# Pair sums of the key scores: from one-hot products on TensorE to rows spread through DRAM and added

### Which function is being tuned?

```python
sim = einsum('pbnhd,pkhd->pbnhk', q, pk_keys)        # two sets of 64 scores
scores, idx = top_k(sim, 16)
index = idx[0][..., :, None] + 64 * idx[1][..., None, :]
score = scores[0][..., :, None] + scores[1][..., None, :]
final_scores, pk_idx = top_k(score, 16)              # 16 of 256 pair sums
final_scores = softmax(final_scores)
# the weighted sums of 16 rows out of 4096 of keys_table and values_table follow
```

### Which lines change?

The pair sums are no longer made on TensorE. The scores, lowered by the best one and shifted, are transposed once per turn, copied to SBUF and stored to a DRAM scratch of 128 rows x 512 tokens. DMA reads them back spread over the partitions: `first` holds the two rows of scores that a partition needs for all tiles (0.5 MB), `second` one row for each pair of tiles (four batches of 1 MB). One instruction adds them for two tiles at once (128x1024): POOL for 14 of 16 pairs of tiles, VectorE for pairs 3 and 10. ScalarE and VectorE also work on two tiles at once, with the exponential now in PSUM. Every key tile takes one plain f32 product; the high and low halves of weights and table are gone. The candidate sums and the threshold move from POOL to VectorE, and the ranking runs two turns ahead.

```diff
-AHEAD = 3
 LAG = 4
-RING = 6
-GROUP, SPLIT = 4, 3
+RING = 4
+TWINS = JT // 2
+BY_VECTOR = (3, 10)
+BATCH_OF = 4
+A_ROWS = NK
...
         @block.sync
         def _(sp):
-            for hd in range(2, H):
+            def store(n):
+
+                j = n % 2
+                sp.wait_ge(s["abcopy"], n + 1)
...
+                sp.dma_start(rows_d[j], abt[:]).then_inc(s["stored"], 16)
+
+            def fetch_first(n):
+
+                j = n % 2
+                sp.wait_ge(s["stored"], 16 * (n + 1))
...
+                src = rows_d[j, 0:A_ROWS].rearrange("(i h) t -> i (h t)", h=2)
+                sp.dma_start(first[:, j].rearrange("p h t -> p (h t)"),
+                             src.unsqueeze(1).broadcast_to([NK // 2, 4, 2 * S])).then_inc(first_in[j], 16)
+
+            def fetch_second(n, i):
+
+                if n:
+                    sp.wait_ge(s["added_z"], pooled_before(n - 1, BATCH_OF * (i + 1)))
...
+                at = slice(BATCH_OF * i, BATCH_OF * (i + 1))
+                src = rows_d[n % 2, A_ROWS:].rearrange("(s q) t -> s q t", s=4)[:, at].rearrange("s q t -> s (q t)")
+                sp.dma_start(second[:, at].rearrange("p q t -> p (q t)"),
+                             src.unsqueeze(0).broadcast_to([NK // 2, 4, BATCH_OF * S])).then_inc(second_in[i], 16)
...
+            for n in range(N):
+                store(n)
+                fetch_first(n)
+                for i in range(BATCHES):
+                    fetch_second(n, i)
+                if n % B == B - 1 and 2 <= n // B + 1 < H:
+                    fetch_table(n // B + 1)
...
         @block.gpsimd
...
-            def low_weights(g):
-
-                high_ready(pool, g)
-                r = g % RING
-                G.tensor_tensor(wlow[:, r, :], wt[:, r, :], whigh[:, r, :].bitcast(F32), ALU.subtract).then_inc(s["wlow"], 1)
...
+            def sum_pair(n, x):
+
+                g = n * TWINS + x
...
+                if g >= RING:
+                    pool.wait_ge(s["weight"], g - RING + 1)
+                G.tensor_tensor(zpool[:, x % RING], first[:, n % 2], second[:, x].unsqueeze(1).broadcast_to([P, 2, S]), ALU.add).then_inc(s["added_z"], 1)
+
             for n in range(N):
...
+                for x in range(TWINS):
+                    if x not in BY_VECTOR:
+                        sum_pair(n, x)
...
         @block.tensor
...
-            def pair_scores(g):
...
-                T.matmul(Z[jp % 4][:], sel[:, jp // (JT // 4) % 2, jp % (JT // 4), :], pieces[:, n % 2, jp // (JT // 4), :],
-                         start=True, stop=True).then_inc(s["zready"], 1)
...
+            def product(g):
...
+                if jp % 2 == 0:
+                    pe.wait_ge(s["weight"], x + 1)
+                T.matmul(KV[:], table[:, hd % 2, jp, :], wt[:, x % RING, jp % 2], start=jp == 0,
+                         stop=jp == JT - 1).then_inc(s["product"], 1)
...
+                    if jp == TURN_AT and n + 1 < N:
+                        turn_fin(n + 1)
...
         @block.scalar
...
-            def high_weights(g):
-                act.wait_ge(s["weight"], g + 1)
-                A.activation(whigh[:, g % RING, :], wt[:, g % RING, :], ACT.Copy).then_inc(s["whigh"], 1)
+            def copy_turned(n):
+
+                act.wait_ge(s["abturned"], n + 1)
...
+                A.activation(abt[:], SC[:], ACT.Copy).then_inc(s["abcopy"], 1)
+
+            def exps(x):
...
+                if x >= 2:
+                    act.wait_ge(s["weight"], x - 1)
+                A.activation(k["twin"][x % 2][:], zpool[:, i % RING], ACT.Exp).then_inc(s["exp"], 1)
...
+                        if jp == ABT_AT:
+                            copy_turned(n + 1)
...
         @block.vector
...
-            def table_high(hd, q):
...
-                V.tensor_copy(high, raw).then_inc(s["thigh"], 1)
-
-            def table_low(hd, q):
...
-                V.tensor_tensor(low, raw, high.bitcast(F32), ALU.subtract).then_inc(s["tlow"], 1)
-
...
+            def weights(x):
+
+                n, i = x // TWINS, x % TWINS
+                e.wait_ge(s["exp"], x + 1)
+                if x >= RING:
+                    e.wait_ge(s["product"], 2 * (x - RING) + 2)
+                V.scalar_tensor_tensor(wt[:, x % RING].rearrange("p h t -> p (h t)"), zpool[:, i % RING].rearrange("p h t -> p (h t)"), -SHIFT,
+                                       k["twin"][x % 2][:].rearrange("p h t -> p (h t)"), ALU.is_ge, ALU.mult).then_inc(s["weight"], 1)
+
+            def sum_pair(n, x):
...
+                V.tensor_tensor(zpool[:, x % RING], first[:, n % 2], second[:, x].unsqueeze(1).broadcast_to([P, 2, S]), ALU.add).then_inc(s["summed"], 1)
...
+                    if jp % 2 == 0:
+                        weights((n * JT + jp) // 2)
+                    elif jp // 2 + 3 in BY_VECTOR:
+                        sum_pair(n, jp // 2 + 3)
```

More of the change, by code:

```diff
@@ L129, in sb @@
             return scope.enter_context(nc.sbuf_tensor(name, shape, dt))
-        bank = [ctx.enter_context(nc.psum_tensor(f"bank{i}", [P, 512], F32)) for i in range(8)]
+        twin = [ctx.enter_context(nc.psum_tensor(f"bank_twin{i}", [P, 2, 512], F32)) for i in range(2)]
+        bank = [twin[i // 2][:, i % 2] for i in range(4)]
+        bank += [ctx.enter_context(nc.psum_tensor(f"bank{i}", [P, 512], F32)) for i in range(4, 8)]
         k = {
             "bank": bank,
+            "twin": twin,
             "h": sb("h", [P, NT, D]),
@@ L838, in sem @@
             return c.enter_context(nc.semaphore(f"k_{name}"))
-        table, thigh, tlow, sel, ident16 = t["table"], t["thigh"], t["tlow"], t["sel"], t["ident16"]
+        table = t["table"]
         cmask, selz, identb = t["cmask"], t["selz"], k["identb"]
[L842 to L848, removed]
+        fin = sb("fin", [P, S])
+        abt = sb("abt", [P, S])
+        first = sb("first", [P, 2, 2, S])
+        second = sb("second", [P, TWINS, S])
+        zpool = sb("zpool", [P, RING, 2, S])
+        wt = sb("w", [P, RING, 2, S])
+        ss = sb("ss", [P, TT, 2, NK])
         rest = sb("rest", [P, TT, 2, NK])
@@ L872, in memory_turns @@
         s = {x: sem(x) for x in (
[L873 to L876, removed]
+            "xturned", "xhigh", "xlow", "zpieces", "zinv", "pool", "scores", "sscopy",
+            "tops", "zexp", "fin", "abturned", "abcopy", "added_z", "exp", "weight",
+            "product", "kvcopy", "qready", "qcopy", "zrow", "zrcopy", "zbcast", "kready", "vproj", "vready",
+            "sim", "peaked", "prob", "probt", "ptcopy", "attout", "added", "dve",
+            "stored", "second_in0", "second_in1", "second_in2", "second_in3", "first_in0", "first_in1", "summed")}
+        first_in = (s["first_in0"], s["first_in1"])
+        second_in = (s["second_in0"], s["second_in1"], s["second_in2"], s["second_in3"])
         block = c.enter_context(nc.Block())
@@ L914, in table_split_before, with pooled_before @@
[L914 to L922, removed]
+            return Z[it], (KV, SC)[it % 2], (X, Y)[it % 2], zpool[:, it, 0], wt[:, it, 0]
+        def pooled_before(n, x):
+            return n * (TWINS - len(BY_VECTOR)) + sum(1 for y in range(x) if y not in BY_VECTOR)
@@ L968, in inverse_pieces @@
                 G.tensor_copy(zp[:, j, 2], zleft[:, 1]).then_inc(s["zpieces"], 1)
-            def low_weights(g):
-                high_ready(pool, g)
-                r = g % RING
-                G.tensor_tensor(wlow[:, r, :], wt[:, r, :], whigh[:, r, :].bitcast(F32), ALU.subtract).then_inc(s["wlow"], 1)
[L976 to L980, removed]
-            for n in range(N):
[L982 to L987, removed]
-                        if jp == 27:
-                            inverse_pieces(n + 1)
-                    if split(jp):
-                        low_weights(n * JT + jp)
+            def sum_pair(n, x):
+                g = n * TWINS + x
+                if x == 0:
+                    pool.wait_ge(first_in[n % 2], 16 * (n // 2 + 1))
+                pool.wait_ge(second_in[x // BATCH_OF], 16 * (n + 1))
+                if g >= RING:
+                    pool.wait_ge(s["weight"], g - RING + 1)
+                G.tensor_tensor(zpool[:, x % RING], first[:, n % 2], second[:, x].unsqueeze(1).broadcast_to([P, 2, S]), ALU.add).then_inc(s["added_z"], 1)
+            for n in range(N):
+                for x in range(TWINS):
+                    if x not in BY_VECTOR:
+                        sum_pair(n, x)
+                    if x == 2 and n == 0:
+                        inverse_pieces(0)
+                    if x == 13 and n + 1 < N:
+                        inverse_pieces(n + 1)
         @block.tensor
@@ L1000, in scores @@
                 if n and i == 0:
-                    pe.wait_ge(s["pieces"], 2 * n)
+                    pe.wait_ge(s["abcopy"], n)
                 to, at = SC[:, x * P:(x + 1) * P], slice(b * S + x * P, b * S + (x + 1) * P)
@@ L1008, in scores @@
                     last.then_inc(s["scores"], 1)
-            def turn_pieces(n, r):
```

(219 more changed lines are left out.)

196 lines of the change are left out of this document (55 added, 141 removed).

### What does the profiler show before the change?

One profiled execution on the slowest core, in us unless ns is written; L12 is line 12 of the kernel. 1 busy time (PEld: TensorE's weight loads), 2 busy tenths in 40 slices (PEclk: granted clock), 3 DMA queues, 4 the chain that ended last, 5 costly groups with the idle time before them and its releaser, 6 DMA issues. The chain is left out here.

```text
span 793.6 us, 14384 instructions; the slowest of 8 cores (790.0 to 793.6 us)
## 1 busy us (share of the span) xinstructions
PE 758.8 (96%) x4150; PEld 527.1 (66%) x4150; DVE 693.0 (87%) x2015; ACT 657.8 (83%) x1352; POOL 598.3 (75%) x694
## 2 busy tenths in 40 slices
PE   7987889999999999999999999999999999999887
PEld 6936556766666767676766666766676767677564
DVE  6886799999999999999999999999999998675565
ACT  6632789998999999999999999999999999985554
POOL 0642599897888888888888888889898988873710
PEclk9999899999999999999999999999999999999999
DMA  8300000020002000200020002000100000000000
GB/s 233 116 1 1 1 1 0 1 107 1 2 1 107 1 1 2 106 2 1 2 95 12 2 1 81 28 1 1 70 38 1 1 1 1 1 1 1 1 2 13
DMA packets 5079, 20.64 MB, mean 26 GB/s; under 512 B 2577, under 2 KB 3160, under 8 KB 3946
## 3 DMA queue, kind: packets, MB, share of 16 engines
q1 hardware_dynamic: 5002, 19.73, 7.2%
HBM read 19.46 MB, written 0.26 MB: 25 GB/s over the span
## 5 line engine op out<-in xcount | busy, mean ns | idle before, releaser
L974 POOL TENSOR_TENSOR k_wlow<-k_w,k_whigh 128x512 fp32r<-128x512 f32 x384 | 495.6, 1314 | 77.0 <-ACT k_whigh L1263 76.9
L1453 DVE SCALAR_TENSOR_TENSOR k_w<-bank,k_ew 128x512 f32<-128x512 f32 x512 | 345.8, 680 | 27.5 <-PE bank L1060 11.9
L1259 ACT ACTIVATE k_ew<-bank 128x512 f32<-128x512 f32 x512 | 302.6, 603 | 13.9 <-PE bank L1029 12.8
L1263 ACT ACTIVATE k_whigh<-k_w 128x512 fp32r<-128x512 f32 x384 | 244.5, 637 | 36.0 <-DVE k_w L1453 34.2
L1052 PE MATMUL bank<-k_whigh,k_thigh 128*128 128x512 f32 x384 | 216.0, 562 | 2.9 <-ACT k_kvs L1275 2.9
L1029 PE MATMUL bank<-k_pieces,k_sel 128*128 128x512 f16 x512 | 197.0, 386 | 4.0 <-DVE k_w L1453 3.6
L1060 PE MATMUL bank<-k_wlow,k_thigh 128*128 128x512 f32 x384 | 154.8, 403 | 0.0
L1057 PE MATMUL bank<-k_whigh,k_tlow 128*128 128x512 f32 x384 | 154.2, 401 | 0.0
L1055 PE MATMUL bank<-k_w,k_table 128*128 128x512 f32 x256 | 133.3, 603 | 0.0
L1029 PEld LDWEIGHTS bank<-k_pieces,k_sel 128*128 128x128 f16 x512 | 53.7, 105 | 85.1 <-issue 49.5
L1052 PEld LDWEIGHTS bank<-k_whigh,k_thigh 128*128 128x128 f32 x384 | 74.8, 195 | 25.3 <-issue 16.7
(11 more groups left out here) (306 smaller groups left out, 1092.0 us busy)
## 6 DMA issues: line engine op xcount, KB each, us to landing
k_table<-in_table SPq DMA_DIRECT2D x8, 2048.0 KB, 8.6
k_sel<-in_pair_sel SPq DMA_DIRECT2D x1, 512.0 KB
wtab<-in_w_tables SPq DMA_DIRECT2D x1, 288.0 KB, 3.2
bxcx<-in_ssm_bc SPq DMA_DIRECT2D x1, 256.0 KB, 4.0
wk<-in_wq_pk_keys SPq DMA_DIRECT2D x1, 256.0 KB, 5.3
e_w<-in_w SPq DMA_DIRECT2D x1, 256.0 KB
e_pick<-in_expert_pairs SPq DMA_DIRECT2D x1, 256.0 KB
out<-h SPq DMA_DIRECT2D x2, 128.0 KB, 2.0
```

The costliest lines, as they stand in the source:

```text
L974: G.tensor_tensor(wlow[:, r, :], wt[:, r, :], whigh[:, r, :].bitcast(F32), ALU.subtract).then_inc(s["wlow"], 1)
L1259: A.activation(ew[:, g % 4, :], Z[g % 4][:], ACT.Exp).then_inc(s["exp"], 1)
L1263: A.activation(whigh[:, g % RING, :], wt[:, g % RING, :], ACT.Copy).then_inc(s["whigh"], 1)
L1453: V.scalar_tensor_tensor(wt[:, g % RING, :], Z[g % 4][:], -SHIFT, ew[:, g % 4, :], ALU.is_ge, ALU.mult).then_inc(s["weight"], 1)
```

### What were the times without the change?

| what | value |
|---|---|
| time, median of 3 runs | 797.17 us (796.81 to 797.79) |
| span of the profiled execution, slowest core | 793.6 us (cores: 790.0 to 793.6) |
| busy over the span: TensorE, VectorE, ScalarE, POOL | 758.8, 693.0, 657.8, 598.3 us |
| busy from 400 to 483 us: TensorE, VectorE, ScalarE, POOL | 82.4, 79.1, 75.8, 72.1 us |
| granted TensorE clock, 400 to 483 us | 1.00 |
| DMA, 8 table loads of 2048 KB among it | 20.64 MB, 26 GB/s over the span |
| first pair scores of turn 0 | 83.9 us |

### What was predicted before the run?

TensorE, POOL and VectorE, each near 37 us a turn, were to interlock at 38.3 us, saving 22 us over 16 turns; with about 8 us added ahead of turn 0, 797 - 22 + 8 = 783 us, range 762 to 808.

### What happened to the run time?

Run time went up by 14.1%.

The changed kernel takes 909.08 us (median of 4 runs, 903.14 to 913.36) against 796.99 us: a ratio of 1.1406, 95% interval 1.1358 to 1.1454, 112 us slower. 783 us was forecast, with a range to 808.

What follows compares the result with a forecast made beforehand.

Steps and rivals of the forecast that it cites:

- the turn of 38.3 us: Repeating turn: TensorE, POOL and VectorE, each near 37 us, interlock at 38.3 us instead of 39.7, saving 22 us over 16 turns.
- TensorE would ask for 37.4 us a turn: TensorE per turn: dropped pair-score matmuls on eight plain tiles and smaller transposes save some 2.3 us, leaving about 37.4 us.
- POOL at some 37 us a turn: POOL per turn: 14 double-width adds make 36.1 us, with the reciprocal's pieces some 37; subtractions and candidate sums go.
- VectorE stays near 37 us: VectorE per turn: loses the table split, about 7 us; gains two adds of 3.3 us each plus candidate work.
- The way to slower: Each turn's start: POOL waits for late-stored rows; 2.5 us stall plus 37.3 us work makes 39.8 us, total 807; slower 0.24.
- Eight microseconds ahead of turn 0: Before turn 0: a store, 1.5 MB of spread rows (about 6.5 us) and a wide add, less old pieces, cost about 8 us.

### Why was the prediction wrong?

The main cause of the 112 us: the change put two waits into every turn, and the forecast gave the turn almost none. At the start of a turn POOL waits for the rows that come back through DRAM; later TensorE waits for the scaled keys, which VectorE makes only after candidate sums that POOL's long adds hold up. With loads that take the rows of the turn before, so that the first wait is gone, the kernel took 863.6 us, 45.5 less; without the candidate sums on VectorE, which leaves 1.4 us of the second, 872.3 us, 36.8 less; with both 828.7 us, 80.4 less. So 80 of the 112 us go with these two, and they add; up to 16 of the 80 are the plain work of the sums.

The step that failed is the turn of 38.3 us, that is, the one microsecond allowed for three engines near 37 us that wait for one another. The turn took 46.3 us, 6.5 us more than its busiest engine: from 300 to 640 us TensorE, VectorE and POOL were busy 292.1, 287.3 and 250.7 of 340 us, which is 39.8, 39.1 and 34.1 us of a turn.

- **TensorE would ask for 37.4 us a turn: right in size.** With both waits out it was busy 315.1 of 340 us, which is 37.9 us of a turn of 40.9. The plain product did not cost more than the three split ones and the pair scores. But TensorE no longer set the pace: in the changed kernel it was busy 39.8 us, at a granted clock of 0.93, of a turn of 46.3.
- **POOL at some 37 us a turn: a little high.** It was busy 34.1 us a turn. POOL's work was not the limit; it idled 217.7 us before its adds, 175.0 of them after its first add.
- **"VectorE stays near 37 us", with the candidate work at its plain cost: 2 us too low in its sum, and wrong in which instructions wait.** VectorE was busy 39.1 us a turn. The forecast took the price of waiting behind POOL for VectorE's two wide adds (pairs 3 and 10) from the table split before, 3.3 us each where 2.03 us was measured, and took none for the small instructions that moved to the same engine. Beside POOL's adds `k_under` (the scores less the best one) took 1.74 us, with POOL idle 0.29; `k_sm` (a step of the threshold), four elements wide, 1.67 us (median) against 0.16. Over the sixteen turns `k_under`, the candidate sums `k_cand`, `k_sm` and the two adds held VectorE for 26.1 + 42.7 + 24.6 + 65.1 = 158.5 us, 9.9 us a turn; at the durations with POOL idle they come to 0.29 + 0.77 + 0.16 + 2 x 1.21 = 3.6 us. What VectorE lost is not only time: the scaled keys stand behind these instructions in its order, and TensorE waited 4.5 us for them in one turn (up to 439.05 us), 55.4 us between 150 and 820 us.
- The Trainium skill, page "SBUF — State Buffer", section "Who interferes with whom", says that a VectorE instruction with two SBUF inputs contends with a POOL instruction that reads SBUF, that one in a two-port mode contends with POOL too, and that one with at most one SBUF input outside those modes does not; whichever issues first keeps the shared port pair for its whole instruction, and the other blocks. The trace agrees: `k_under`, with two inputs in SBUF, took 1.74 us beside POOL's adds, while the subtraction with one input in PSUM took 0.42 us with POOL busy or idle. Whether `k_sm`, with one input, ran in a two-port mode no run shows.
- **38.3 us a turn, one microsecond for the interlock of three engines near 37: wrong by 8 us, the step that failed.** Nearly equal loads per turn hide that the loads lie unequally inside it. At the start POOL had no lead and the others waited for it; later VectorE and TensorE were behind, and POOL waited for a free buffer, 107.5 us between 150 and 820 us.
- **The way to slower, POOL waiting for the rows at each turn's start, 807 us: the right mechanism, as one of two, and too cheap.** It was priced as 2.5 us of stall on 37.3 us of work. It counted the rows as stored after two thirds of the turn before, which holds in ScalarE's order of tiles; POOL runs ahead of that, and in the turn before 421.56 us it had two of its 14 adds left when the store was issued. Loads of the earlier rows, with no wait, shortened the turn from 46.3 to 43.0 us. Loading the first batch ahead of the others did not help (912.1 us), which leaves the late store and what follows it: 2 us for the store and 8 us for the first 1.5 MB.
- **Eight microseconds ahead of turn 0: too few.** POOL's first add began at 95.7 us where the first pair scores had begun at 83.9, 11.8 us later, and the first turn's product was copied 20.0 us later than before, 15.5 with both waits out.

A third price was not in the forecast. After the stall TensorE ran at the lower of its two clocks, and 18 filling matmuls in the gap raised the granted clock from 0.94 to 0.99 and gave 896.3 us, 12.8 less. This price is not simply on top of the two waits: with both out and no filler the granted clock from 300 to 640 us was 0.97, where the changed kernel had 0.93.

What stays open: with both waits out the kernel still takes 31 us more than before, about 15.5 up to the first copy and 1.2 us in each later turn. In those turns `k_sm` and the two adds still wait behind POOL (26.3 + 54.9 us in all, 41.3 us at their durations with POOL idle), but no run took that away. Nor did a run change the ring of four pairs of tiles, so its part is not known. Leaving out the candidate sums also leaves out their plain work, 1.1 us a turn, so up to 16 of the 36.8 us are that work and not the waiting; no run kept the work and took only the waiting away.

### What carries over to other kernels?

When work moves to VectorE beside long POOL instructions, price those that read only SBUF by the time that POOL's one instruction may still run, not by their size (here 1.74 us for 0.29), and look at what stands behind them in VectorE's order. When data go through DRAM between two stages, lay the store so early that store, issue and landing (10 to 12 us here) fit before the next stage runs dry; a first batch loaded alone did not replace that (912.1 us against 909.1). Nearly equal busy sums of several engines over a stage were no forecast of its length here (39.8 and 39.1 us busy in a turn of 46.3): look at where in the stage each load lies and which engine then has a lead.

### What did the hardware show that was not expected?

A VectorE instruction over 128x4 elements took 1.67 us beside POOL's adds and 0.16 us alone, and it ended as POOL's add did. POOL is held in return: the add that it began at 428.50 us, beside a wide add of VectorE, took 3.34 us, where the median is 2.36. A plain f32 matmul of 128 columns was recorded as two instructions and took 0.23 us (8.2 us for 36), so a filler of 36 was twice what was meant. One idle stretch of 4.5 us on TensorE was followed by some 8 us in which the granted clock was 0.50 and then 0.80.
